# Layer-1 attention of a two-layer model: probabilities normalised before their transposes, V as the stationary operand

### What is the reference?

```python
Q = (query @ Wq).reshape(b, q_len, G, Hpg, dh) / sqrt(dh)   # G = 4, Hpg = 4, dh = 16
K = (key @ Wk).reshape(b, kv_len, G, dh)
V = (value @ Wv).reshape(b, kv_len, G, dh)
scores = einsum('bqghd,bkgd->bghqk', Q, K) + m * rel
w = softmax(where(mask, scores, neg), axis=-1)
out = einsum('bghqk,bkgd->bqghd', w, V).reshape(b, q_len, 256)
x = x + out @ Wo
# then: layer norm, router over 8 experts (top 2), and for each expert e
#   h = up * silu(gate);   x += share[e] * (h @ expert_down[e])
```

### What does the change do?

In layer 1 VectorE sums each exponentiated tile and takes the reciprocal (`b1_den`), GpSimd multiplies the tile with it (`b1_norm`), and only then TensorE transposes it. V loses its ones, is the stationary operand with 32 columns, and the transposed probabilities move, 256 columns at a time; the eight products of a batch go to four quarters of the partitions of one bank and come out transposed, so the transposes of the result and the scaling in `b1_att` go. ScalarE copies that bank to `attT`. The rounding of an expert's activation (`act1_high`) moves from VectorE to ScalarE, and the order of work in the step changes on every engine. TensorE's loop over the steps 5 to 7 is written out.

```diff
+            def b1_norm(b, u):
+                hold(pool, S["rden1_set"], 4 * b + u + 1)
+                s = soft[:, u, :].rearrange("p (h c) -> p h c", c=CTX)
+                pool.tensor_tensor(s, s, rden1[:, u, :, None].broadcast_to([P, 8, CTX]), ALU.mult)\
+                    .then_inc(S["norm_set"], 1)
 # GpSimd, layer1
                 if 4 in stages:
                     d1_low(b - 4, 7)
+                if 2 in stages:
+                    b1_norm(b - 2, 0)
+                    b1_norm(b - 2, 1)
                 if 1 in stages:
                     a1_keys(b - 1)
+                if 2 in stages:
+                    b1_norm(b - 2, 2)
                 if 0 in stages:
                     a1_rstd(b)
-                if 3 in stages:
-                    for e in range(6):
+                if 2 in stages:
+                    b1_norm(b - 2, 3)
+                if 3 in stages:
+                    for e in range(5):
                         d1_low(b - 3, e)
...
 # ScalarE
             def b1_attT(b):
-                at_least(act, S["att_T"], BATCH + b + 1)
+                at_least(act, S["pv_mm"], ST * BATCH + b + 1)
                 at_least(act, S["o_mm"], BATCH + b)
-                act.activation(attT[:].rearrange("p k s -> p (k s)"), banks[0][:, :], ACT.Copy)\
+                act.activation(attT[:].rearrange("p k s -> p (k s)"), banks[4][:, :], ACT.Copy)\
                     .then_inc(S["attT_set"], 1)
+            def d1_high(b, e):
+                at_least(act, S["act1_set"], E1 * b + e + 1)
+                at_least(act, S["down1_mm"], E1 * b + e - 1)
+                act.activation(act1_high[e % 2][:].bitcast(F32R), act1[e % 2][:], ACT.Copy).then_inc(S["act1h_set"], 1)
 # ScalarE, layer1
+                if 4 in stages:
+                    d1_high(b - 4, 7)
...
                 if 3 in stages:
                     d1_silu(b - 3, 0)
                     d1_silu(b - 3, 1)
+                    d1_high(b - 3, 0)
                 if 1 in stages:
                     a1_q(b - 1)
+                if 3 in stages:
+                    d1_silu(b - 3, 2)
+                    d1_high(b - 3, 1)
                 if 2 in stages:
                     b1_softT(b - 2, 2)
                     b1_softT(b - 2, 3)
                 if 3 in stages:
-                    for e in range(2, 5):
+                    d1_silu(b - 3, 3)
+                    d1_high(b - 3, 2)
+                if 2 in stages:
+                    b1_attT(b - 2)
+                if 3 in stages:
+                    for e in range(4, 8):
                         d1_silu(b - 3, e)
-                if 2 in stages:
-                    b1_attT(b - 2)
-                if 3 in stages:
-                    d1_silu(b - 3, 5)
-                    d1_silu(b - 3, 6)
-                    d1_silu(b - 3, 7)
+                        d1_high(b - 3, e - 1)
 # TensorE
-            def b1_pv(b, j):
-                at_least(pe, S["softT_set"], 4 * b + 2 * j + 2)
-                at_least(pe, S["att_set"], ST * (BATCH + b) + j)
+            def b1_pv(b):
+                at_least(pe, S["softT_set"], 4 * b + 4)
+                at_least(pe, S["attT_set"], BATCH + b)
+                probs = softT.rearrange("p (j m) (g s) -> p m g j s", j=ST, g=4)
                 for r in range(PAIRS):
-                    mm = pe.matmul(banks[4][:, 2 * VW * r:2 * VW * r + 2 * VW],
-                                   softT[:, 2 * j + r // 4, P * (r % 4):P * (r % 4) + P],
-                                   v_blk[1][:, b, r].rearrange("p a d -> p (a d)"), start=True, stop=True)
+                    m, g = r // 4, r % 4
+                    mm = pe.matmul(banks[4][32 * g:32 * g + 32, SEQ * m:SEQ * m + SEQ],
+                                   v_blk[1][:, b, r].rearrange("p a d -> p (a d)"), probs[:, m, g], start=True, stop=True)
                 mm.then_inc(S["pv_mm"], 1)
...
 # TensorE, layer1 (b1_T2, the transposes of the result, is deleted)
                 if 1 in stages:
                     a1_q(b - 1)
+                if 3 in stages:
+                    d1_down(b - 3, 0)
+                    d1_gu(b - 3, 2)
                 if 2 in stages:
                     b1_T(b - 2, 2)
                     b1_T(b - 2, 3)
-                    b1_pv(b - 2, 0)
-                if 3 in stages:
-                    d1_down(b - 3, 0)
-                    d1_gu(b - 3, 2)
+                if 3 in stages:
                     d1_down(b - 3, 1)
                     d1_gu(b - 3, 3)
                 if 2 in stages:
-                    b1_pv(b - 2, 1)
+                    b1_pv(b - 2)
                 if 3 in stages:
                     d1_down(b - 3, 2)
                     d1_gu(b - 3, 4)
                 if 2 in stages:
-                    b1_T2(b - 2)
+                    b1_o(b - 2)
                 if 3 in stages:
                     d1_down(b - 3, 3)
                     d1_gu(b - 3, 5)
                     d1_down(b - 3, 4)
-                if 2 in stages:
-                    b1_o(b - 2)
                 if 3 in stages:
                     d1_gu(b - 3, 6)
                     d1_down(b - 3, 5)
...
-            with pe.Fori(5, BATCH) as b:
+            for b in range(5, BATCH):
                 layer1(b)
 # VectorE (b1_att, two per batch, is deleted)
+            def b1_den(b, u):
+                at_least(dve, S["soft_set"], 4 * b + u + 1)
+                at_least(dve, S["norm_set"], 4 * (b - 1) + u + 1)
+                dve.tensor_reduce(den1[:, u, :], soft[:, u, :].rearrange("p (h c) -> p h c", c=CTX), AX.X, ALU.add)\
+                    .then_inc(S["den1_set"], 1)
+                at_least(dve, S["den1_set"], 4 * b + u + 1)
+                dve.reciprocal(rden1[:, u, :], den1[:, u, :]).then_inc(S["rden1_set"], 1)
...
             def d1_mul(b, e):
...
-                dve.tensor_copy(act1_high[e % 2][:].bitcast(F32R), act1[e % 2][:])\
-                    .then_inc(S["act1h_set"], 1)
 # VectorE, layer1
                 if 2 in stages:
                     b1_max(b - 2, 1)
+                    b1_den(b - 2, 0)
                 if 4 in stages:
                     d1_acc(b - 4, 7)
                 if 2 in stages:
                     b1_max(b - 2, 2)
+                    b1_den(b - 2, 1)
+                if 3 in stages:
+                    c1_share(b - 3)
+                if 2 in stages:
                     b1_max(b - 2, 3)
-                if 3 in stages:
-                    c1_share(b - 3)
+                    b1_den(b - 2, 2)
                 if 0 in stages:
                     a1_stat(b)
+                if 2 in stages:
+                    b1_den(b - 2, 3)
                 if 3 in stages:
                     d1_mul(b - 3, 0)
                     d1_mul(b - 3, 1)
...
```

More of the change, by code:

```diff
@@ L144, in build @@
         v_blk = [early[:, 0:NV].rearrange("p (b r a v) -> p b r a v", b=BATCH, r=PAIRS, a=2),
-                 sb("v_blk1", [P, BATCH, PAIRS, 2, VW])[:]]
+                 sb("v_blk1", [P, BATCH, PAIRS, 2, DH])[:]]
         kT = [early[:, NV:NV + NK].rearrange("p (k c) -> p k c", k=KC), sb("kT1", [P, KC, BATCH * CTX])[:]]
@@ L261, in build @@
         great = sb("great", [P, 4, 8])
+        den1, rden1 = (sb(n, [P, 4, 8]) for n in ("den1", "rden1"))
         soft = prob[:].rearrange("p j m s -> p j (m s)")
@@ L295, in build @@
                   "bias1_in", "mask1_in", "mask_u_in", "mask_b_set", "e1_w_in", "sum_in0", "sum_in1", "x2_set",
-                  "k1_set", "s1_mm", "great_set", "sub_set", "soft_set", "soft_T", "softT_set", "x3_set", "h1_T",
[1 row of a table added]
                   "hT1_set", "hTr_set", "hT1h_set", "whigh_set", "wlow_set", "wparts_set", "act1h_set", "act1l_set",
@@ L592, in layer1 @@
                 if 3 in stages:
+                    d1_low(b - 3, 5)
                     d1_low(b - 3, 6)
@@ L777, in b1_softT @@
                 at_least(act, S["soft_T"], 4 * b + u + 1)
-                at_least(act, S["pv_mm"], ST * (BATCH + b))
+                at_least(act, S["pv_mm"], ST * BATCH + b)
                 act.activation(softT[:, u, :], banks[SOFT_BANK[u]][:, :], ACT.Copy).then_inc(S["softT_set"], 1)
             def b1_attT(b):
-                at_least(act, S["att_T"], BATCH + b + 1)
+                at_least(act, S["pv_mm"], ST * BATCH + b + 1)
                 at_least(act, S["o_mm"], BATCH + b)
-                act.activation(attT[:].rearrange("p k s -> p (k s)"), banks[0][:, :], ACT.Copy)\
+                act.activation(attT[:].rearrange("p k s -> p (k s)"), banks[4][:, :], ACT.Copy)\
                     .then_inc(S["attT_set"], 1)
@@ L824, in layer1 @@
                 if 3 in stages:
-                    for e in range(2, 5):
-                        d1_silu(b - 3, e)
+                    d1_silu(b - 3, 3)
+                    d1_high(b - 3, 2)
                 if 2 in stages:
@@ L829, in layer1 @@
                 if 3 in stages:
-                    d1_silu(b - 3, 5)
-                    d1_silu(b - 3, 6)
-                    d1_silu(b - 3, 7)
```

(50 more changed lines are left out.)

### What did one profiled run look like?

One profiled execution on the slowest core, in us unless ns is written; L12 is line 12 of the kernel. 1 busy time (PEld: TensorE's weight loads), 2 busy tenths in 40 slices (PEclk: granted clock), 3 DMA queues, 4 the chain that ended last, 5 costly groups with the idle time before them and its releaser, 6 DMA issues.

```text
span 764.3 us, 11764 instructions
## 1 busy us (share of the span) xinstructions
PE 612.2 (80%) x3736; PEld 516.8 (68%) x3736; DVE 454.1 (59%) x1210; ACT 180.4 (24%) x391; POOL 280.9 (37%) x326
## 2 busy tenths in 40 slices
PE   6589899898897378466466329699999999999995
PEld 4368788887887356455354215387979797888885
DVE  2335878867877743112112744468786878778574
ACT  0112222222221102111111013042433515242320
POOL 3243314213223036667767743132322232221121
PEclk9566566566565579667767657599999999999998
DMA  6380110000000218777764343000000000000000
GB/s 173 106 264 15 32 31 15 18 30 14 16 31 30 67 43 232 182 173 168 198 150 69 45 119 101 12 1 1 15 15 2 14 0 14 0 15 1 15 15 15
DMA packets 34577, 46.93 MB, mean 61 GB/s; under 512 B 6830, under 2 KB 28342, under 8 KB 34534
## 3 DMA queue, kind: packets, MB, share of 16 engines
q1 hardware_dynamic: 24998, 35.44, 15.2%
q0 software_dynamic: 7680, 10.33, 7.8%
q10 hardware_dynamic: 1856, 0.63, 0.4%
HBM read 32.44 MB, written 13.92 MB: 61 GB/s over the span
## 4 chain that ended last, share of the span: by engine, by line
PE 32%; DMA 16%; issue 8%; POOL 4%; DVE 4%; ACT 1%; POOLq 0%; SPq 0%; DVEq 0%; ACTq 0%
PE bank L91 5%; DMA sum_scratch<-y_a,give 5%; DMA sum_scratch<-y_b,give 5%; DMA sum_scratch<-x_all,give 5%; PE bank L93 5%; PE bank L92 4%; PE bank L1141 4%; PE bank L1163 3%; PE bank L1181 2%; POOL act_low L577 2%; PE bank L1143 1%; DMA late<-sum_scratch 1%; PE bank L974 1%; PE bank L1156 1%; PE bank L1197 1%
## 5 line engine op out<-in xcount | busy, mean ns | idle before, releaser
L577 POOL TENSOR_TENSOR act_low<-act,act_high 128x256 fp32r<-128x256 f32 x64 | 46.9, 732 | 113.9 <-DVE act_high L1734 113.9
L91 PE MATMUL bank<-hT,hit_cut 128*128 128x256 f32 x256 | 75.3, 294 | 0.0
L92 PE MATMUL bank<-hT_low,hit_cut 128*128 128x256 f32 x256 | 72.3, 283 | 0.0
L897 PEld LDWEIGHTS bank<-early,prob 128*128 128x128 f32 x256 | 55.5, 333 | 2.7 <-DVE prob L1355 2.7
L897 PE MATMUL bank<-early,prob 128*128 128x34 f32 (+1 forms) x256 | 55.4, 403 | 1.7 <-DVE prob L1355 1.7
L93 PE MATMUL bank<-hT,late_cut 128*128 128x256 f32 x192 | 54.8, 285 | 0.0
L800 ACT ACTIVATE silu<-bank 128x256 f32<-128x256 f32 x64 | 23.8, 383 | 116.6 <-PE bank L93 116.5
L91 PEld LDWEIGHTS bank<-hT,hit_cut 128*128 128x128 f32 x256 | 49.1, 192 | 2.2 <-issue 2.0
L1746 DVE SCALAR_TENSOR_TENSOR delta<-bank,share_c,delta 128x256 f32<-128x256 f32 x112 | 48.8, 477 | 1.8 <-PE bank L93 1.1
L92 PEld LDWEIGHTS bank<-hT_low,hit_cut 128*128 128x128 f32 x256 | 49.1, 192 | 0.2
L1730 DVE TENSOR_TENSOR act<-silu,bank 128x256 f32<-128x256 f32 x64 | 26.8, 419 | 35.8 <-ACT silu L800 35.2
(11 more groups left out here) (235 smaller groups left out, 1490.9 us busy)
## 6 DMA issues: line engine op xcount, KB each, us to landing
late<-in_gu SPq DMA_DIRECT2D x8, 768.0 KB, 5.3
late<-in_down SPq DMA_DIRECT2D x8, 384.0 KB, 6.7
x_all<-in_gu SPq DMA_DIRECT2D x4, 768.0 KB, 5.4
sum_scratch<-zrow SPq DMA_DIRECT2D x18, 128.0 KB, 2.4
x_all<-in_x SPq DMA_DIRECT2D x8, 256.0 KB, 2.7
sum_scratch<-x_all SPq DMA_DIRECT2D x8, 256.0 KB, 2.1
rows_scratch<-h_rows SPq DMA_DIRECT2D x8, 256.0 KB, 2.2
hit<-in_gu SPq DMA_DIRECT2D x8, 256.0 KB, 6.1
```

Source lines behind the costliest of these rows:

```text
L91: pe.matmul(out, left[0].bitcast(F32R), right[0].bitcast(F32R), start=start, stop=False)
L92: pe.matmul(out, left[0].bitcast(F32R), right[1].bitcast(F32R), start=False, stop=False)
L577: pool.tensor_tensor(act1_low[e % 2][:].bitcast(F32R), act1[e % 2][:], act1_high[e % 2][:], ALU.subtract)\
L897: mm = pe.matmul(banks[PV_BANK[j]][:, 2 * VW * r:2 * VW * r + 2 * VW], prob[:, r % 4, r // 4, P * j:P * j + P], v_blk[0][:, b, r].rearrang ...
```

### How fast was the old version?

| | |
|---|---|
| time, median of 3 runs | 766.25 us (755.79 to 769.23) |
| span of the profiled execution | 764.3 us (its own time is not listed apart from the three) |
| TensorE matmuls busy | 612.2 us (80%) |
| VectorE busy | 454.1 us (59%) |
| GpSimd busy | 280.9 us (37%) |
| ScalarE busy | 180.4 us (24%) |
| layer-1 steps | from about 460 us to the end |

### What was predicted before the run?

TensorE, busy 19.86 of 20 us, was taken to set the pace in the second layer's steady steps. Net 6 + 1 + 4.5 - 2.4 = 9 us for each of eight batches gave 839, some 9 for the clock 848 us, range 806 to 885.

### Faster or slower?

Slower: a run takes 13.9% more time than it did.

The changed kernel takes 868.8 us (median; 865.72 to 879.0) against 764.07 us before (755.79 to 769.23): a ratio of 1.139, with a 95% interval of 1.130 to 1.148. It is slower by about 105 us. One of the four runs of the changed kernel, the one of 879.0 us, fell in a slower state of the chip, and the ratio leaves such runs out. The profiled execution took 868.85 us, its span is 867.0 us.

A forecast was written before the change was run, and what follows sets the result against it.

The forecast's parts named there:

- Three waits of about 2 us a step for the late rounding, 6 us: Second layer's step: TensorE idles about 2 us for each of three experts, nothing else covering the late rounding; 6 us a batch.
- Another 1 us, where the V product, the output projection or transposes cover most: Second layer's step: two more experts' waits mostly covered by V product and output projection, one half by transposes; 1 us.
- 4.5 us of new idling ahead of the step's first down product: Before the first expert's multiply: VectorE's reductions and reciprocals, 3.6 us, and TensorE's covering work, some 2.9 us, moved behind; 4.5 us.
- A gain of 2.4 us a batch on TensorE: V product from 3.74 to about 1.89 us a batch, result's transposes (0.6 us) gone; about 20 us in all.
- Nine us for a lower clock: Whole kernel: clock was 0.79 where TensorE was less packed, so some 9 us were added.
- The strongest way to the other side: Second layer: waits overlap with unseen slack, column quarters run side by side, the 20 us gain stays: 746 us; faster 0.07.

### Why was the prediction right, and where its sizes were off?

The forecast was slower, 848 us with a range of 806 to 885; 868.8 us was measured. The main cause of the measured outcome is the place of an expert's rounding in ScalarE's list, behind the next expert's silu. With the rounding alone put back on VectorE the changed kernel fell from 868.8 to 804.07 us; left on ScalarE but ahead of the next silu it took 802.97 us; and the kernel before with only this late rounding took 846.73 us against 761.66. It is the order and not the engine, and it takes 65 of the 105 us.

- *Three waits of about 2 us a step for the late rounding, 6 us.* The mechanism was right. After the gate and up matmuls of expert e + 1 come its silu (0.38 us), the rounding of expert e (0.41) and GpSimd's difference (0.73), and TensorE, which has nothing between, stood still 1.58 us each time, 4.7 us in three (some 1.8 us in three of the seven steps). The estimate of the hand-overs was too long. What the forecast left out is the last batch, where no other work stands between the experts: seven waits of 1.58 us, 11.1 us.
- *Another 1 us, where the V product, the output projection or transposes cover most.* One step of the trace had 0.26, 0.58 and 0 us.
- *4.5 us of new idling ahead of the step's first down product, from four reductions on VectorE and from covering work moved behind.* It was 5.90 to 6.48 us. Both reasons were shown: with the normalisation left out (the rounding on VectorE) the kernel fell from 804.07 to 785.15 us and the wait from between 5.78 and 6.75 to between 4.14 and 4.90 us; with two tiles' transposes then put back ahead of that product it fell to 774.83 us, and the wait to 3.04 to 3.40 us. The path was not quite the one forecast: the expert's multiply waited for silu, not for VectorE. In the changed kernel ScalarE's fourth exponential stands ahead of the first silu, and it sat idle 4.22 us for VectorE's fourth subtraction, which has two reductions and the router's share ahead of it. With the share put behind it again (the rounding on VectorE) the kernel gained only 8 us (795.94), since GpSimd's two later multiplications were nearly as late. The 14 us that the kernel without normalisation and with the transposes put back still took over the 760.63 us of the kernel before (ratio 1.016), with less work on TensorE, were not taken apart: its matmuls still waited 32.4 us for GpSimd's difference, against 5.3 in the kernel before, and the new places of the V product and the output projection and the written-out loop were not tried by themselves.
- *A gain of 2.4 us a batch on TensorE.* This term was too small, through a miscount: the eight matmul records of the query projection were taken for eight products, but each product of this type leaves two records, so they are four (the sixteen with V are eight), and eight at that rate would take 2 x 1.89 = 3.78 us. The new V product took 1.07 us. Its products go to four column quarters and ran some 3.5 times as fast as that, which fits quarters that run side by side. With the transposes the gain is 2 x 1.87 + 0.6 - 1.07 = 3.3 us a batch, 26 us in all where about 20 were forecast. The Trainium skill, "TensorEngine Tiling (Array Packing)", section "Key Properties", says that different tiles can load and multiply in parallel; the 1.07 us agree.
- *Nine us for a lower clock.* This was the term that was most too small. Take 764, TensorE's added waits for GpSimd's difference (98.3 - 5.3 = 93 us) and the gain of 26: that makes 831, and 38 us are missing to 868.8. They lie in TensorE's busy time: from 460 us on it grew from 281.8 to 291.7 us although there was less to do, while its idle time grew by 93 us. Rows of the changed kernel show where such time goes: right after the wait of 6.03 us the clock was at its lower level for the whole of 4 us. It was full where that step's waits were 1.58 us; in another step, after three waits of some 1.8 us, it was mostly at the lower level for 12 us, with TensorE busy in 11.81 of them (window, length, busy us of TensorE, its weight loads, VectorE, ScalarE and GpSimd, granted clock, DMA):

```profile
628.00:640.00 12.00, 11.81 (x43) 7.93 (x44) 6.76 (x21) 3.58 (x6) 1.31 (x2) 0.57 0.00 0
...
754.00:758.00 4.00, 3.95 (x18) 3.95 (x19) 0.88 (x2) 0.00 (x0) 0.00 (x0) 0.50 0.00 0
...
768.00:782.00 14.00, 9.26 (x67) 7.88 (x66) 7.11 (x19) 2.92 (x8) 3.07 (x5) 1.00 0.00 1
```

In the 4 us from 754 TensorE was busy 3.95 and did one down product and one gate product, which take 0.7 and 1.4 us at full clock (6 and 12 matmuls, 0.118 us apart). Summing (1 - granted clock) times the length over the stretches from 460 us gives 50 us after and 17 before: 33 us, if TensorE was busy all that time. Counted in windows of 1 us, and only for the time in which it was busy, it is 38 us after and 12 before: 26 us. So of the 38 us the clock makes some 26 to 33, and the rest stays open. These sums are argued from rows; no run held the clock fixed. The Trainium skill, "TensorE: Matmul & The Clock Gate", section "What's actually happening", has the clock at 2.4 or 1.2 GHz, the lower one after idle time; 0.50 and 1.00 are those two levels, and a mean such as 0.76 is a mixture. Here the lower level came after waits of some 1.8 us too.

So the time came out 21 us over the forecast. The forecast's waits come to 8 x 11.5 = 92 us, and the measured ones grew by 93, which is in part luck: the first wait was dearer (43.6 us in seven steps, 36 in eight forecast), and the late rounding, with the last batch, a little cheaper (54.7 us, 56 forecast). The gain was larger than forecast, and the clock, with what stays open, took some 38 us instead of 9.

The strongest way to the other side, a gain of 20 us with all waits absorbed by slack, failed at the slack: TensorE's gain was there, and larger, but no slack absorbed the waits, because TensorE had been busy 19.86 of 20 us and its other work lay behind the waiting instruction in its list.

### What carries over to other kernels?

Where engines run lists in order, a small operation moved to an idle engine brings the waits of everything listed ahead of it: ask what that instruction waits for, and which work of the bottleneck engine lies between that event and the consumer. Here 0.41 us of rounding, 64 times, on an engine that was idle 3.29 us before the silu ahead of it cost 65 us, and moving it one place up in the list gave them back. When work is removed from the engine that sets the pace, look also at whose latency it covered, and count the clock that its waits cost.

### What did the runs show of the hardware?

- Eight f32 products with 32 stationary and 256 moving columns, to four quarters of a bank's partitions, took 1.07 us, where four with 128 stationary columns and as many moving took 1.89 us.
- A wait of 6 us on TensorE cost more than its length: the clock was 0.50 for the next 4 us. Short waits did so in some steps and not in others: with three of 1.58 us in 14 us it stayed at 1.00, and after three of some 1.8 us in another step it was 0.57 in the mean over the next 12 us.
- VectorE's small operations with two inputs in memory stretched to the end of GpSimd's long ones. In the changed kernel (order of time, VectorE and then GpSimd):

```profile
744.71 0.87 DVE L1711 TENSOR_TENSOR wpair<-wpair,egap 128x2 f32<-128x2 f32 x1
...
746.73 0.90 DVE L1719 TENSOR_TENSOR share_c<-chosen_w 128x16 f32<-128x16 f32 x1
...
744.53 1.05 POOL L579 TENSOR_TENSOR prob<-prob,rden 128x512 f32<-128x512 f32 x1 [1.86 <-DVE rden L1665]
745.53 2.07 POOL L558 TENSOR_TENSOR k_blk<-kT,cst 128x512 f32<-128x512 f32 x2
```

The two-column product took 0.87 us, and 0.16 before; both it and GpSimd's multiplication ended at 745.58. The next such pair ended at 747.63 and 747.60. The Trainium skill, "SBUF — State Buffer", section "Who interferes with whom", says that a VectorE instruction with two inputs in SBUF contends with a GpSimd one that reads SBUF; these ends agree.
